# Expert outputs of the last mixture summed in memory by adding stores, in place of stores, a read-back and vector additions

## The edit

In the third mixture alone, both result rows of a node now go to the same row of `rows_y`. At the start of `experts`, SyncE stores the residual `k.X` into the first 3125 rows in ten transfers and one row of `b2` values for each of 128 spare rows. Each slot's store is an indirect transfer that adds to what is in memory. The first waits for the eleven starting transfers; each later one waits until the one before has landed. After the last, SyncE copies the 3125 rows from memory to the output in two transfers. The read-back, VectorE's 50 additions and the stores from `k.X` are gone for this mixture. `Placed` computes other target and source rows: source is the row number in the layout of `rows_x`, target is the row in tile order, and unused places point at the spare row of their partition.

```diff
@@ -3207,8 +3202,8 @@
 
 
 
-    def __init__(self, k, ctx, keep, room, free):
-        self.k, self.keep, self.free = k, keep, free
+    def __init__(self, k, ctx, keep, room, free, summed):
+        self.k, self.keep, self.free, self.summed = k, keep, free, summed
         self.hot_r = room[0:P, 2816:6016].bitcast(bf16).rearrange("p (j r) -> p j r", r=128)
         self.hot_q = room[0:P, 0:2800].bitcast(bf16).rearrange("p (f j q) -> p f j q", f=2, q=SLOTS)
         self.sel, self.tri = k.sb(ctx, [P, T, 8], bf16), k.sb(ctx, [P, P], bf16)
@@ -3239,7 +3234,10 @@
         iota(e, self.order[:, :], [[1, SLOTS]])
         iota(e, self.number[:, :], [[1, 2 * T]], base=1)
         iota(e, self.spot[:, :], [[1, 128]])
-        iota(e, self.rest[:, :], [[128, SLOTS]], base=2 * N + P, up=1)
+        if self.summed:
+            iota(e, self.rest[:, :], [[0, SLOTS]], base=N + P, up=1)
+        else:
+            iota(e, self.rest[:, :], [[128, SLOTS]], base=2 * N + P, up=1)
         iota(e, self.part[:, :], [[0, 1]], up=1).then_inc(*self.tri_set.by())
 
     def tensor(self, e):
@@ -3335,7 +3333,14 @@
         e.tensor_copy(u[:, :], k.PS[:, 7, SLOTS:2 * SLOTS]).then_inc(*vs.by())
         e.wait_ge(*vs.now())
         e.tensor_scalar(second[:, :], u[:, :], float(T + 1), -float(T), ALU.is_ge, ALU.mult)
-        e.tensor_scalar(none[:, :], u[:, :], 0.0, None, ALU.is_equal)
+        e.tensor_scalar(none[:, :], u[:, :], 0.0, None, ALU.is_equal).then_inc(*vs.by())
+        if self.summed:
+            self.vector_tile_rows(e)
+        else:
+            self.vector_choice_rows(e)
+
+    def vector_choice_rows(self, e):
+        k, vs, keep, u, second, none = self.k, self.vs, self.keep, self.u, self.second, self.none
         e.scalar_tensor_tensor(u[:, :], k.PS[:, 7, 0:SLOTS], float(T), u[:, :], ALU.mult, ALU.add).then_inc(*vs.by())
         e.wait_ge(*vs.now())
         e.tensor_scalar(u[:, :], u[:, :], -1.0, None, ALU.add)
@@ -3348,6 +3353,20 @@
         e.tensor_tensor(keep.target[:, :], none[:, :], u[:, :], ALU.add).then_inc(*vs.by())
         e.wait_ge(*vs.now())
         e.tensor_scalar(keep.source[:, :], second[:, :], 0.0, None, ALU.max).then_inc(*vs.by())
+
+    def vector_tile_rows(self, e):
+
+        k, vs, keep, u, second, none = self.k, self.vs, self.keep, self.u, self.second, self.none
+        part = k.PS[:, 7, 0:SLOTS]
+        e.wait_ge(*vs.now())
+        e.tensor_tensor(u[:, :], u[:, :], second[:, :], ALU.add)
+        e.tensor_tensor(none[:, :], none[:, :], self.rest[:, :], ALU.mult).then_inc(*vs.by())
+        e.wait_ge(*vs.now())
+        e.scalar_tensor_tensor(second[:, :], part, float(T), u[:, :], ALU.mult, ALU.add)
+        e.scalar_tensor_tensor(u[:, :], u[:, :], float(P), part, ALU.mult, ALU.add).then_inc(*vs.by())
+        e.wait_ge(*vs.now())
+        e.tensor_scalar(keep.source[:, :], second[:, :], -1.0, 0.0, ALU.add, ALU.max)
+        e.scalar_tensor_tensor(keep.target[:, :], u[:, :], -float(P), none[:, :], ALU.add, ALU.add).then_inc(*vs.by())
 
 
 def experts(k, keep, room, hid, scale, norm, out):
@@ -3375,16 +3394,18 @@
         xts = [take(256).rearrange("p (k n) -> p k n", k=2) for _ in range(2)]
         hts = [take(hid).rearrange("p (c n) -> p c n", c=nh) for _ in range(2)]
         ys = [k.sb(ctx, [128, D]) for _ in range(4)]
-        parts = [range(t, t + 5) for t in range(0, T, 5)]
-        if hid < 1024:
+        parts, summed = [range(t, t + 5) for t in range(0, T, 5)], out is not None
+        if hid < 1024 and not summed:
             got = k.sb(ctx, [P, 5, 2, 5, D])
+        elif summed:
+            got = None
         else:
             got = w1f[0:P, 0:5 * 10 * D].rearrange("p (g c t d) -> p g c t d", g=5, c=2, t=5)
         row_in, y_stored, got_in = k.softs("row_in", 4), k.softs("y_stored", 4), k.sigs("got_in", 5)
         con_set, row_turned, row_out, up_full, h_out, down_full, y_out, used = (
             k.sig(s) for s in ("con_set", "slot_turned", "slot_out", "up_full", "h_out", "down_full", "y_out",
                                "got_used"))
-        stored = k.sig("stored")
+        stored, begun = k.sig("stored"), k.sig("sums_begun")
         keep.signals()
         best = k.YT[0:2 * N, :].rearrange("(c p t) d -> p c t d", p=P, c=2)
 
@@ -3394,17 +3415,22 @@
         with k.block() as block:
             @block.sync
             def _(e):
+                if summed:
+                    sums = k.YT[0:N, :].rearrange("(t p) d -> p t d", p=P)
+                    for ts in parts:
+                        two_starts(e, sums[:, ts[0]:ts[-1] + 1, :], k.X[:, ts[0]:ts[-1] + 1, :], begun)
+                    e.wait_ge(*keep.b2_in.at(16))
+                    e.dma_start(k.YT[N:N + 128, :], keep.b2s[:, 0, :]).then_inc(*begun.by(16))
                 for s in y_stored:
                     e.wait_ge(*s.at(16 * (SLOTS // 4)))
+                if summed:
+                    two_starts(e, out.rearrange("(p t) d -> p (t d)", p=P),
+                               k.YT[0:N, :].rearrange("(p t) d -> p (t d)", p=P), stored)
+                    e.wait_ge(*stored.now())
+                    return
                 for n, ts in enumerate(parts):
                     for c in range(2):
                         two_starts(e, got[:, n, c, :, :], best[:, c, ts[0]:ts[-1] + 1, :], got_in[n])
-                if out is not None:
-                    rows = out.rearrange("(t p) d -> p t d", p=P)
-                    for n, ts in enumerate(parts):
-                        e.wait_ge(*used.at(10 * (n + 1)))
-                        two_starts(e, rows[:, ts[0]:ts[-1] + 1, :], k.X[:, ts[0]:ts[-1] + 1, :], stored)
-                    e.wait_ge(*stored.now())
 
             @block.gpsimd
             def _(e):
@@ -3418,8 +3444,16 @@
                     n = i - 2
                     if 0 <= n < SLOTS:
                         e.wait_ge(*y_out.at(n + 1))
-                        e.indirect_dma_start(k.YT, indirect(keep.target[:, n:n + 1]), ys[n % 4][:, :],
-                                             None).then_inc(*y_stored[n % 4].by(16))
+                        if summed:
+                            if n == 0:
+                                e.wait_ge(*begun.at(16 * 11))
+                            else:
+                                e.wait_ge(*y_stored[(n - 1) % 4].at(16 * ((n - 1) // 4 + 1)))
+                            e.indirect_dma_start(k.YT, indirect(keep.target[:, n:n + 1]), ys[n % 4][:, :], None,
+                                                 compute_op=ALU.add).then_inc(*y_stored[n % 4].by(16))
+                        else:
+                            e.indirect_dma_start(k.YT, indirect(keep.target[:, n:n + 1]), ys[n % 4][:, :],
+                                                 None).then_inc(*y_stored[n % 4].by(16))
 
             @block.tensor
             def _(e):
@@ -3517,7 +3553,8 @@
                     for c in range(nh):
                         m = e.activation(hts[n % 2][:, c, :], hidden(n, c), ACT.Gelu, bias=cons[n % 4][:, c:c + 1])
                     m.then_inc(*h_out.by())
-                keep.scalar_weights(e, norm)
+                if not summed:
+                    keep.scalar_weights(e, norm)
 
 
 def mixture(k, XW, made, hid, W1, Wr, bias, norm, b2, CC, W2, residual, twice,
@@ -3536,9 +3573,9 @@
             routing = Routing(k, c, turned, a[Wr], a[bias] if bias else None, keep)
             rows_out = [k.sig("rows_out"), k.sig("late_rows_out")]
             if hid < 1024:
-                placed = Placed(k, c, keep, XT[:, :, :].rearrange("p h n -> p (h n)"), [])
+                placed = Placed(k, c, keep, XT[:, :, :].rearrange("p h n -> p (h n)"), [], out is not None)
             else:
-                placed = Placed(k, c, keep, XW[:, :, :].rearrange("p t d -> p (t d)"), rows_out)
+                placed = Placed(k, c, keep, XW[:, :, :].rearrange("p t d -> p (t d)"), rows_out, False)
             with k.block() as block:
                 @block.sync
                 def _(e):
```

More of the change, by code:

```diff
@@ L3097, in scalar_weights @@
     def scalar_weights(self, e, norm):
-        if norm is not None:
-            e.wait_ge(*self.logits_made.at(1))
-            e.activation(self.L[:, :, :], self.L[:, :, :], ACT.Exp).then_inc(*self.logits_exp.by())
+        e.wait_ge(*self.logits_made.at(1))
+        e.activation(self.L[:, :, :], self.L[:, :, :], ACT.Exp).then_inc(*self.logits_exp.by())
     def vector_weights(self, e, norm):
@@ L3105, in vector_weights @@
         sx = s1[:, :, :].broadcast_to([P, T, 8])
[L3106 to L3109, removed]
         e.tensor_reduce(s1[:, :, 0], L[:, :, :], AX.X, ALU.max).then_inc(*ws.by())
```

## The program it belongs to

```python
def _L3_ffn_ref(x, Wg, bg, W1, b1, W2, b2):
    gate_scores = x @ Wg + bg
    _, idx = jax.lax.top_k(gate_scores, 2)
    mask = jax.nn.one_hot(idx, 8, dtype=x.dtype).sum(axis=-2)
    h = jax.nn.gelu(jnp.einsum('td,edh->teh', xf, W1) + b1[None], approximate=False)
    y = jnp.einsum('teh,ehd->ted', h, W2) + b2[None]
    return jnp.einsum('ted,te->td', y, mf)
...
x = x + _L3_ffn_ref(_layernorm(x)[None], L3_ffn_Wg, ...)[0]
return x                                   # (3125, 256) float32
```

## Where the time went without the edit

| what | value |
|---|---|
| time, median of 3 | 4840.98 us (4840.8 to 4857.48) |
| the profiled execution's own time / its span | 4847.05 us / 4845.4 us |
| busy: TensorE, VectorE, ScalarE, GpSimd | 73%, 55%, 33%, 27% of the span |
| mean granted TensorE clock | 0.848 of full speed |
| memory read / written | 331.25 MB / 84.36 MB |
| first and last start of a result store in the last mixture | 4598.8 us, 4801.9 us |

### Profiler output for the unedited kernel

One profiled execution on the slowest core, in us unless ns is written; L12 is line 12 of the kernel. 1 busy time (PEld: TensorE's weight loads), 2 busy tenths in 40 slices (PEclk: granted clock), 3 DMA queues, 4 the chain that ended last, 5 costly groups with the idle time before them and its releaser, 6 DMA issues. The chain is left out here.

```text
span 4845.4 us, 63922 instructions
## 1 busy us (share of the span) xinstructions
PE 3549.3 (73%) x22424; PEld 2939.3 (61%) x22424; DVE 2677.0 (55%) x6839; ACT 1618.7 (33%) x4184; POOL 1291.3 (27%) x1348
## 2 busy tenths in 40 slices
PE   3355555666345555587889999997999879969796
PEld 3244434455334334466776888886457879969795
DVE  5465556754445555568864888887212433344444
ACT  1133333311123223335544666665111123221131
POOL 6454454245355455400000000000000022210063
PEclk8676766778667676789999999998999989989898
DMA  5233333233333333345400000003455431134324
GB/s 152 79 102 99 101 110 98 78 102 101 106 90 102 100 107 109 98 116 148 106 14 1 1 1 1 1 1 76 111 129 143 154 102 38 38 85 136 131 71 123
DMA packets 178026, 419.53 MB, mean 87 GB/s; under 512 B 58688, under 2 KB 103410, under 8 KB 177216
## 3 DMA queue, kind: packets, MB, share of 16 engines
q1 hardware_dynamic: 116800, 251.73, 18.7%
q0 software_dynamic: 60928, 164.04, 11.9%
HBM read 331.25 MB, written 84.36 MB: 86 GB/s over the span
## 5 line engine op out<-in xcount | busy, mean ns | idle before, releaser
L838 POOL DMA_INDIRECT sb<-features,sb x850 | 832.3, 979 | 773.3 <-DVE sb L903 528.0
L2125 PE MATMUL ps<-sb 128*128 128x125 f32 x5184 | 635.6, 279 | 71.1 <-DVE sb L2189 70.0
L2125 PEld LDWEIGHTS ps<-sb 128*128 128x128 f32 x5184 | 595.1, 192 | 111.6 <-DVE sb L2189 110.4
L3518 ACT ACTIVATE sb<-ps,sb 128x128 f32<-128x128 f32 x784 | 220.1, 375 | 566.7 <-PE ps L3444 502.7
L2156 ACT ACTIVATE sb<-ps 128x125 f32<-128x125 f32 x1296 | 330.1, 273 | 223.6 <-PE ps L2125 194.8
L1207 PE MATMUL ps<-sb 128*125 128x260 f32 x1700 | 396.8, 394 | 7.7 <-PEq L1205 6.4
L3444 PE MATMUL ps<-sb 128*128 128x128 f32 x3136 | 389.3, 280 | 13.2 <-DVE sb L3489 11.3
L545 DVE TENSOR_SCALAR sb<-sb 128x782 bf16<-128x782 f16 x425 | 189.8, 495 | 369.0 <-PE ps L619 125.8
L619 PE MATMUL ps<-sb 128*125 128x392 bf16 x850 | 272.9, 491 | 162.1 <-issue 76.1
L1207 PEld LDWEIGHTS ps<-sb 128*125 128x125 f32 x1700 | 330.6, 195 | 95.6 <-issue 40.9
L3458 PE MATMUL ps<-sb 128*128 x1568 | 373.3, 385 | 18.9 <-ACT sb L3518 11.5
(11 more groups left out here) (359 smaller groups left out, 5520.7 us busy)
## 6 DMA issues: line engine op xcount, KB each, us to landing
sb<-adj SPq DMA_DIRECT2D x125, 683.6 KB
neg<-sb SPq DMA_DIRECT2D x25, 683.6 KB
adj<-sb SPq DMA_DIRECT2D x25, 683.6 KB
sb<-neg SPq DMA_DIRECT2D x25, 683.6 KB
sb<-rows_y SPq DMA_DIRECT2D x30, 560.0 KB
sb<-in_L_ffn_W SPq DMA_DIRECT2D x16, 1024.0 KB
sb<-features,sb POOLq DMA_INDIRECT x850
sb<-adj SPq DMA_DIRECT2D x125, 79.3 KB
```

Of the source, the lines that this page charges most:

```text
L838: e.indirect_dma_start(hgs[i % 4][:, w, :], None, k.HR, indirect(ids[i % 3][:, w:w + 1])).then_inc(*hg_in[i % 4].by(16))
L2125: return e.matmul(sums(n, g)[:, 0, :], V[:, y, (4, 0, 5, 1, 2, 3)[g], :], self.old_h(n)[:, y, :], start=False, stop=y == 1, skip_group_che ...
L3518: m = e.activation(hts[n % 2][:, c, :], hidden(n, c), ACT.Gelu, bias=cons[n % 4][:, c:c + 1])
```

## Measured

Run time went up by 0.71%.

The change made the kernel slower: 4881.9 us (median of 10) against 4845.83 us (median of 10), a ratio of 1.0071 with a 95% interval of 1.0058 to 1.0084, or 36 us. The profiled execution of the changed kernel took 4893.83 us, with a span of 4892.3 us.

What follows compares the result with a forecast made beforehand. The prediction took the chain of adding stores as the limit: first add 1.5 us after 4598.8, 55 links 258.5, last landing 4.4, copy 15.5, ending at 4878.7 against 4845.4, 33 us slower; 4874 us, between 4810 and 4935.

Steps and rivals of the forecast that it cites:

- The limit before was TensorE: Last mixture's slots: TensorE busy for the whole stretch at nearly full clock, one slot every 3.74 us.
- The stores before ran several at once: Last mixture before the change: the result stores run beside TensorE, several at once.
- A plain store one at a time: Last mixture's slots: 2.91 us to landing plus 0.27 us to GpSimd's start, 3.2 us, just inside the slot.
- An adding link of 4.7 us: Chain of adding stores: an estimate between 3.2 and 4.9 us, nearer the serial end; 55 links make 258.5 us.
- a gather and a store in series (4.9): Adding store's link: reading target rows, 1.70 us after a gather's issue, then writing fully in series gives 4.9 us.
- The end: After the last store: tail of some 41 us replaced by a copy of about 15.5 us, some 26 us saved.
- The 227 GB/s: Rate of the old tail, taken for the 3.2 MB copy: 14 us, about 15.5 with its fixed cost.
- The beginning: First add of the last mixture: about 1.5 us later than 4598.8 before, as the residual's store must land first.
- The way to the other side: Adding chain: read and write overlap, link under 3.74 us, TensorE sets the pace, 4815 us; faster had 0.34.

## Review

### Why the prediction was right, and where its terms were off

The forecast was 33 us slower, 4874 us; measured were 36 us slower. The main cause is the wait of each adding store for the landing of the one before. It made one slot of the last mixture take 4.67 us in place of TensorE's 3.69 us, or 53.9 us over 55 slots, while the shorter end gave back only 21.8 us. With adding stores that didn't wait for each other a slot took 3.69 us and the whole kernel 0.9956 of the time before; with plain stores that did wait it took 3.72 us and 0.9964. Only both together were slow: with both, the ratio was 1.0071.

That TensorE sets the pace before, and the chain of adds after, was forecast rightly. The size of a link came out close because terms that were off made up for each other, and that part is luck.

**The limit before was TensorE.** Right: it was busy for all of the stretch at a slot of 3.74 us, and after the change for 168.49 of 198 us.

**The stores before ran several at once.** This did not hold: a plain store landed about 2.9 us after it began (an estimate: the issue of 1.47 us and 1.44 us from issue to landing, by the last store before), and the next began 3.74 us after it. So most of them already ran one at a time, which fits with the order alone costing nothing.

**A plain store one at a time would just fit into a slot, at 3.2 us.** It fits: with plain stores in the same order TensorE stayed busy throughout. But the parts of the 3.2 us were off. They were 2.91 us to the landing and 0.27 us to the next start; one link seen alone took 2.42 and 0.74 us, 3.16 in all, with the short issue of 0.97 us. After an issue of 1.49 us a link took 3.69 us, against a slot of 3.74. So the slack is between 0.05 and 0.6 us, and the add needs more.

**An adding link of 4.7 us.** Right in size, but its parts were mis-sized and made up for each other. It was bounded from below by the plain link (3.2) and from above by a gather and a store in series (4.9). In the trace, from the landing to the next start it is 0.73 us rather than the 0.27 that was taken from a signal of VectorE to GpSimd. The issue on GpSimd, taken at 1.47 us, had a median of 1.59. At its shortest it was 1.55 us where a plain store's was 0.97; that it rises with the operation was not foreseen. From the end of the issue to the landing it is about 2.2 us (3.82 less 1.59) against 1.45 for a plain store (2.42 less 0.97). So the add gave about 0.8 us to this part, less than half of the 1.70 us of full series with a gather, where the forecast had put in 1.5. The sum, 3.82 and 0.73 and some hundredths between, is 4.6 us. That a term 0.7 us too large met a restart 0.5 us too small is luck.

The Trainium skill, page "DMA: Bandwidth & Descriptors", section "Anatomy of one DMA — SWDGE (gpsimd) path", gives for a transfer of GpSimd a fit of 2.0 us plus its bytes at 436 GB/s. For 131,072 bytes that is an estimate of 2.3 us. By that fit, the trace agrees for the plain store with the short issue, at 2.42 us; the adding store took 3.8 us and lies outside it. The same page of the Trainium skill, in "Rules for kernel authors", says that an accumulating transfer has to wait for an earlier one's semaphore where both touch the same bytes, because a write that lands between its read and its own write is lost; no run here shows such a loss, as adds to common rows always waited.

**The rest of the link, 0.1 us, stays open.** A gather stands behind an add in GpSimd's order, so a waiting add delays it, and the profile puts 14 of the adds' waits down to VectorE. By their order, though, every result but the first was ready 1.2 us or more before its add began, and about 9 us before it for most of the stretch; so late results did not make the link longer. With the gathers seven slots ahead in place of three, the link was 4.58 us rather than 4.67, 5 us in all by one trace of each. Whether the gathers' order or chance made these 5 us is not shown.

**The end.** The saving was forecast as 26 us less the landing of the last add, an end of 19.9 us after the last start in place of 43.5. Measured were 21.7: the landing took 3.8 us (4.4 forecast), and the copy with what follows it 17.9 (15.5 forecast). The copy by itself was done in 12.2 us, faster than forecast; the 5.7 us from its landing to the end of the span had no term. The 227 GB/s came from an average that held such an ending too: before, the last 5.4 us moved only 12 to 17 GB/s.

**The beginning.** The first add was put 1.5 us later, as the residual's store must land first; it was 3.3, and for another reason. The first add began 0.29 us after its own result, so it waited for that and not for the residual. The result was late, as the first gathers ran beside the residual's store: the one in the chain took 4.75 us where the chain before had 2.67, with the transfer engines busy for all of the time from 4602 to 4607 us (0.35 of it from 4590 to 4595 before). That is 2.1 of the 3.3 us by the trace; no run left the residual's store out.

**The way to the other side** was an add that overlaps so well that TensorE keeps the pace, at 4815 us. It didn't happen; the runs with 3.69 and 3.72 us for a slot show what it would have given, a ratio of 0.996, some 20 us faster than before. That is less than the 26 us of the forecast, as in both of them the first store came 2.9 us later from the first gather than before and the end had the 5.7 us or so that were not counted.

### What to carry to other kernels

Before independent transfers are made into a chain, price one link from start to start: issue, landing and the restart after the landing, each at its longest form. Compare it with the pace of the engine that limits the loop. Here 3.16 to 3.69 us beside 3.74 was free, 4.6 us was not, and 55 links turn 0.9 us into some 50 us, more than the 22 us that the shorter end was worth. What stands behind a waiting instruction on the same engine, such as a gather, waits too; here no run shows that it cost anything. And where a profile names what ended a wait, count whether it is the very result that was waited for: here it named VectorE 14 times, and only the first was.

### What the runs showed of the hardware that was not expected

An adding store moves no more bytes by the profile's count, but far more packets: GpSimd's queue had 60928 packets before and 66304 after, at the same 164.04 MB. The 5376 more are 96 for each of the 56 stores. With overlapping adds the transfer share was 0.45, against 0.23 with plain stores, at 71 and 70 GB/s. And GpSimd restarted 0.73 us after the landing of an add, and 0.74 us after that of a plain store, where it starts 0.27 us after a result of VectorE.
